# Folding the query weights in another association, and moving the turn of the maxima, in a fused cross-attention block

**Profiler page.** How to read it: one execution, slowest core, us unless ns; L and a number is a source line. 1 busy time by engine, 2 the same in 40 slices (tenths; PEclk the granted TensorE clock), 3 DMA queues, 4 the chain that set the end, 5 groups by cost and what they waited for, 6 DMA issues and landing times.

```text
span 177.4 us, 4745 instructions
## 1 busy us (share of the span) xinstructions
PE 171.2 (97%) x1800; PEld 149.9 (85%) x1800; DVE 134.4 (76%) x310; ACT 125.6 (71%) x242; POOL 89.1 (50%) x74
## 2 busy tenths in 40 slices
PE   7989999999999999999999999999989999999992
PEld 5777788889889898898988989898759999999991
DVE  3589877896798788779679878897863687777863
ACT  3658788987898888888788888899789432333310
POOL 0378656556664486644666546665586411111210
PEclk9999999999999999999999999999999999999999
DMA  6965133458315424332531511321400000010003
GB/s 167 292 162 155 36 74 104 110 139 267 101 34 145 115 78 121 101 111 55 166 97 38 150 32 30 107 58 32 108 5 0 4 0 30 30 33 30 0 6 118
DMA packets 10278, 15.25 MB, mean 86 GB/s; under 512 B 1552, under 2 KB 5136, under 8 KB 10256
## 3 DMA queue, kind: packets, MB, share of 16 engines
q1 hardware_dynamic: 10256, 14.95, 30.4%
HBM read 9.63 MB, written 1.05 MB: 60 GB/s over the span
## 4 chain that ended last, share of the span: by engine, by line
PE 83%; ACT 5%; DVE 4%; DMA 3%; issue 2%; SPq 2%; DVEq 0%; ACTq 0%
PE ps_t L839 29%; PE ps_a L839 21%; PE ps_c L839 17%; PE ps_s L839 9%; DMA kvp<-kv_tables_dram 3%; PE ps_s L933 2%; SPq L252 2%; PE ps_t L959 1%; PE ps_s L959 1%; ACT p_f L484 1%; ACT p_hi L501 1%; PE ps_t L1138 1%; DVE y L817 1%; PE ps_t L972 1%; DVE xt_lo L610 1%
## 5 line engine op out<-in xcount | busy, mean ns | idle before, releaser
L407 POOL TENSOR_TENSOR p_lo<-p_f,p_hi 128x1024 f16<-128x1024 f32 x32 | 68.5, 2140 | 44.9 <-ACT p_hi L501 44.9
L672 DVE TENSOR_REDUCE mx<-ps_s 128x2 f32<-128x512 f32 x64 | 44.1, 690 | 12.8 <-PE ps_s L839 11.7
L484 ACT ACTIVATE p_f<-ps_t 128x1024 f32<-128x1024 f32 x32 | 32.7, 1023 | 6.6 <-PE ps_t L839 6.5
L501 ACT ACTIVATE p_hi<-ps_t 128x1024 f16<-128x1024 f32 x32 | 32.8, 1026 | 0.0
L665 DVE TENSOR_TENSOR q_hl<-ps_a,q_hl 64x256 fp32r<-64x256 f32 x64 | 27.0, 422 | 2.6 <-ACT q_hl L448 1.3
L839 PEld LDWEIGHTS ps_c<-v_hi,p_hi 128*128 128x128 f16 x256 | 23.7, 98 | 6.2 <-issue 4.0
L839 PE MATMUL ps_s<-k_hi,q_hl 128*128 128x256 f32 x128 | 28.0, 303 | 0.1
L839 PE MATMUL ps_c<-v_hi,p_hi 128*128 128x65 f16 x256 | 26.9, 196 | 0.3 <-DVE cx L682 0.2
L839 PE MATMUL ps_c<-v_lo,p_hi 128*128 128x64 f16 x256 | 26.7, 193 | 0.0
L839 PE MATMUL ps_c<-v_hi,p_lo 128*128 128x65 f16 x256 | 26.7, 193 | 0.0
L839 PE MATMUL ps_t<-q_hl,k_hi 128*128 128x512 f32 x64 | 25.8, 403 | 0.0
(11 more groups left out here) (141 smaller groups left out, 377.2 us busy)
## 6 DMA issues: line engine op xcount, KB each, us to landing
q_hm<-q_hl SPq DMA_DIRECT2D x32, 128.0 KB, 2.2
wo<-w_o_dram SPq DMA_DIRECT2D x8, 320.0 KB, 3.2
f1w<-w_f_dram SPq DMA_DIRECT2D x8, 288.0 KB, 3.2
wq<-w_q_dram SPq DMA_DIRECT2D x8, 256.0 KB, 3.5
out_dram<-y SPq DMA_DIRECT2D x8, 128.0 KB, 1.7
x_sb<-x_rows_dram SPq DMA_DIRECT2D x2, 256.0 KB, 3.9
wkr<-w_kr_dram SPq DMA_DIRECT2D x8, 64.0 KB, 2.5
x_sb<-x_rows_dram SPq DMA_DIRECT2D x1, 512.0 KB, 7.0
```

Of the source, the lines that this page charges most:

```text
L407: nc.gpsimd.tensor_tensor(p_lo[:, b].rearrange("p j h s -> p (j h s)"), p_f32[:, b % 2, :], p_hi[:, b].rearrange("p j h s -> p (j h s)"), ...
L484: nc.scalar.activation(p_f32[:, b % 2, :], scores_t, ACT.Exp)
L501: nc.scalar.activation(p_hi[:, b].rearrange("p j h s -> p (j h s)"), scores_t, ACT.Exp).then_inc(phi_set, 1)
L672: nc.vector.tensor_reduce(mx[:, b, 2 * h:2 * h + 2], ps_s[:, h, :].rearrange("p (c l) -> p c l", c=SC), AX_X, ALU.max).then_inc(max_set, 1)
```

**Old kernel.**

- median of 3 runs: 179.74 us (178.65 to 179.86)
- the profiled execution, its own time: 179.31 us
- its span in the profile: 177.4 us
- granted TensorE clock, mean: 0.998
- PE matmul busy: 171.2 us (97%)
- PE weight loads busy: 149.9 us (85%)
- DVE busy: 134.4 us (76%)
- ACT busy: 125.6 us (71%)
- POOL busy: 89.1 us (50%)
- chain that ended last: PE 83%, ACT 5%, DVE 4%, DMA 3%, issue 2%, SPq 2%

**Reference program.**

```python
B, S, L = (2, 128, 128)   # as called: B 4, S 256, L 256
DIM_Q, H, K, D_C, D_CQ, R = (256, 16, 128, 64, 192, 64)
q_hk = (hidden_q @ Wq.T).reshape(b, s, H, K)
q_big = jnp.einsum('bshk,hkq->bshq', q_hk, w_kc_q)
kv_rope = kv_c * cos[None] + _rotate_half(kv_c) * sin[None]
q_r = jnp.einsum('bshq,hqr->bhsr', q_big, W_qr)
k_r = jnp.einsum('bld,hdr->bhlr', kv_rope, W_kr)
scores = jnp.einsum('bhsr,bhlr->bhsl', q_r, k_r)
attn = jax.nn.softmax(scores, axis=-1)
ctx_c = jnp.einsum('bhsl,bld->bhsd', attn, kv_rope)
ctx_lat = jnp.einsum('bhsd,hkd->bshk', ctx_c, w_kc_kv)
out = ctx_lat.reshape(b, s, H * K) @ Wo.T
# x = x + tanh(g_xattn) * attention(layernorm(x), ctx)
# x = x + tanh(g_ffn) * (layernorm(x) @ (weight * scale).T + bias)
```

**Patch.** The product kc_q^T·W_qr·W_kr·Wq of each head is taken in another order, with the first product turned. Before: G = kcq·wqr (128 x 64 per head), then G^T·Wq (64 x 256 per head), then that turned with W_kr. After: G^T (64 x 128 per head, the heads one above the other), then G·W_kr for both heads in one product with the block-diagonal `wkr` (128 x 128), then Wq^T with the result. The loads of `wq` and `wkr` change places, ScalarE's copy between the second and third product has 128 columns where it had 256, and the transpose of the maxima is issued ahead of the queries in all steps but those in which `short` holds.

```diff
+        SHORT = (STEPS - 6, STEPS - 5, STEPS - 4, STEPS - 2)
@@ sync: the first loads; the reloads change places in the same way
+            load(wkr[:], w_kr[0], wkr_in)
+            load(kvp[:, 0:KV_1], kv_tables[:, 0:KV_1], kvp_in[0])
             load(wq[:], w_q[0], wq_in)
-            load(kvp[:, 0:KV_1], kv_tables[:, 0:KV_1], kvp_in[0])
-            load(wkr[:], w_kr[0], wkr_in)
@@ scalar
-            def fold_mt(p):
+            def fold_gk(p):
                 wait(act, f2_done, p + 1)
-                nc.scalar.activation(mt_sb[:], ps_w(p, 2)[:, 0:DM], ACT.Copy).then_inc(mtsb_set, 1)
+                nc.scalar.activation(gk_sb[:], ps_w(p, 2)[:, 0:P], ACT.Copy).then_inc(gk_set, 1)
@@ tensor, fold_1
-                for h in range(2):
-                    for c in range(2):
-                        ins = mm(ps_w(p, 1)[:, R * h:R * h + R], kcq[:, c, h, :], wqr[:, c, h, :], c == 0, c == 1)
+                for c in range(2):
+                    for h in range(2):
+                        ins = mm(ps_w(p, 1)[R * h:R * h + R, 0:K], wqr[:, c, h, :], kcq[:, c, h, :], c == 0, c == 1)
@@ fold_2
-                wait(pe, wq_in, 16 * (p + 1))
-                for h in range(2):
-                    ins = mm(ps_w(p, 2)[R * h:R * h + R, 0:DM], g_sb[:, R * h:R * h + R], wq[:, h, :], True, True)
-                ins.then_inc(f2_done, 1)
+                wait(pe, wkr_in, 16 * (p + 1))
+                mm(ps_w(p, 2)[:, 0:P], g_sb[:], wkr[:], True, True).then_inc(f2_done, 1)
@@ fold_3
-                wait(pe, mtsb_set, p + 1)
-                wait(pe, wkr_in, 16 * (p + 1))
+                wait(pe, gk_set, p + 1)
+                wait(pe, wq_in, 16 * (p + 1))
                 for c in range(IC):
-                    ins = mm(ps_w(p, 3)[:, P * c:P * c + P], mt_sb[:, P * c:P * c + P], wkr[:], True, True)
+                    for h in range(2):
+                        ins = mm(ps_w(p, 3)[:, P * c + DC * h:P * c + DC * h + DC], wq[:, h, P * c:P * c + P],
+                                 gk_sb[:, DC * h:DC * h + DC], True, True)
@@ step
+                    short = (p <= NP - 3 and b == 3) or g in SHORT
+                    if looks_1 and not short:
+                        turn_maxima(p1, b1)
                     if is_at_most(p, NP - 2) or b + 3 < B:
                         queries_next(p + (b + 3) // B, (b + 3) % B)
-                    if looks_1:
+                    if looks_1 and short:
                         turn_maxima(p1, b1)
```

More of the change, by code:

```diff
@@ L106, in flamingo_kernel @@
         g_sb = sb("g_sb", [P, P])
-        mt_sb = sb("mt_sb", [P, DM])
+        gk_sb = sb("gk_sb", [P, P])
         m_hi = sb("m_hi", [P, 2, IC, P], F32R)
@@ L197, in flamingo_kernel @@
             "ctt_done", "o_done", "xt2_done", "ffn_done"))
-        xthi_set, khi_set, g_set, mtsb_set, mhi_set, nhi_set = (sem(n) for n in (
-            "xthi_set", "khi_set", "g_set", "mtsb_set", "mhi_set", "nhi_set"))
+        xthi_set, khi_set, g_set, gk_set, mhi_set, nhi_set = (sem(n) for n in (
+            "xthi_set", "khi_set", "g_set", "gk_set", "mhi_set", "nhi_set"))
         qhi_set, phi_set, mxt_set = (sem(n) for n in ("qhi_set", "phi_set", "mxt_set"))
@@ L284, in _ @@
             reload(f1w[:], w_f1[1], f1_done, 1, f1w_in)
-            reload(wq[:], w_q[1], f2_done, 1, wq_in)
-            reload(wkr[:], w_kr[1], f3_done, 1, wkr_in)
+            reload(wkr[:], w_kr[1], f2_done, 1, wkr_in)
+            reload(wq[:], w_q[1], f3_done, 1, wq_in)
             load(gate[:], gates.partition_broadcast(P), gate_in)
@@ L289, in _ @@
             reload(f1w[:], w_f1[2], f1_done, 2, f1w_in)
-            reload(wq[:], w_q[2], f2_done, 2, wq_in)
+            reload(wkr[:], w_kr[2], f2_done, 2, wkr_in)
             copy_queries(0, 1)
@@ L294, in _ @@
             put_maxima(0, 1)
-            reload(wkr[:], w_kr[2], f3_done, 2, wkr_in)
+            reload(wq[:], w_q[2], f3_done, 2, wq_in)
             copy_queries(0, 3)
@@ L303, in _ @@
             put_maxima(1, 0)
-            reload(wq[:], w_q[3], f2_done, 3, wq_in)
+            reload(wkr[:], w_kr[3], f2_done, 3, wkr_in)
             copy_queries(1, 2)
@@ L314, in step @@
                     if b == 0 and is_at_most(p, NP - 3):
-                        reload(wkr[:], w_kr[p + 2], f3_done, p + 2, wkr_in)
+                        reload(wq[:], w_q[p + 2], f3_done, p + 2, wq_in)
                     if b == 0:
@@ L323, in step @@
                     if b == 2 and is_at_most(p, NP - 4):
-                        reload(wq[:], w_q[p + 3], f2_done, p + 3, wq_in)
+                        reload(wkr[:], w_kr[p + 3], f2_done, p + 3, wkr_in)
             for p in range(1, NP):
@@ L492, in exps @@
                     if is_at_most(p, NP - 3):
-                        fold_mt(p + 2)
+                        fold_gk(p + 2)
                     elif p == NP - 1:
@@ L522, in _ @@
             nc.scalar.activation(warm[:, 1:2], eps[:], ACT.Tanh)
-            fold_mt(0)
+            fold_gk(0)
             turned_high(0)
@@ L530, in _ @@
             turned_high(1)
-            fold_mt(1)
+            fold_gk(1)
             normal_tile(4)
@@ L854, in fold_2, with fold_3 @@
                 wait(pe, g_set, p + 1)
+                wait(pe, wkr_in, 16 * (p + 1))
+                mm(ps_w(p, 2)[:, 0:P], g_sb[:], wkr[:], True, True).then_inc(f2_done, 1)
+            def fold_3(p):
+                wait(pe, gk_set, p + 1)
                 wait(pe, wq_in, 16 * (p + 1))
-                for h in range(2):
-                    ins = mm(ps_w(p, 2)[R * h:R * h + R, 0:DM], g_sb[:, R * h:R * h + R], wq[:, h, :], True, True)
-                ins.then_inc(f2_done, 1)
-            def fold_3(p):
-                wait(pe, mtsb_set, p + 1)
-                wait(pe, wkr_in, 16 * (p + 1))
                 for c in range(IC):
-                    ins = mm(ps_w(p, 3)[:, P * c:P * c + P], mt_sb[:, P * c:P * c + P], wkr[:], True, True)
+                    for h in range(2):
+                        ins = mm(ps_w(p, 3)[:, P * c + DC * h:P * c + DC * h + DC], wq[:, h, P * c:P * c + P],
+                                 gk_sb[:, DC * h:DC * h + DC], True, True)
                 ins.then_inc(f3_done, 1)
@@ L911, in folded @@
                 if 1 <= b and 0 <= p <= NP - 3:
-                    wait(pe, (None, g_set, mtsb_set, mlo_set)[b], p + 3)
+                    wait(pe, (None, g_set, gk_set, mlo_set)[b], p + 3)
             def scores_t(p, b):
```

**After the run.** New time over old: 0.9884, so faster.

The kernel after the change takes 177.19 us (median of 4 runs, 176.99 to 177.69) beside 179.44 us for the kernel before on the same chip; the ratio is 0.9884, 95% interval 0.9839 to 0.9928. A second measurement of the same change, on another occasion with 12 runs, gave 178.08 us beside 179.43 us, ratio 0.9927 (0.9899 to 0.9954). One of the 12 took 555.46 us; it counts as slow and is left out of the ratio, and nothing here explains it. So the change is faster, by 0.7 to 1.2 per cent.

A forecast was written before the change was run, and what follows sets the result against it. The prediction took TensorE to bound the kernel wherever the change acts; 1.3 us from the folds and 0.8 us from the turn made about 2.1 us saved, so 177.7 us, range 176.4 to 179.3 us.

The forecast's parts named there:

- Folding: In each pair's three folds: 1.64 us of chain against 1.86, 0.22 saved per pair, 1.3 us over six pairs.
- The first fold costs 0.58 us: In each pair's first fold: eight instructions alternating between two array halves over 128 columns take 0.58 us, before 0.84.
- The turn covers a bare float32 weight load: Ahead of the first query matmul: up to 0.08 us saved in 18 steps, at most 1.4 us, 0.8 counted.
- The strongest way to slower: Turn ahead of queries: TensorE waits 0.25 us for late maxima in most of 18 steps, 4 us lost, 181.5; held unlikely.
- Nothing gained at the start: Folds of the two pairs at the start: counted as nothing, since that stretch waits for a DMA.

**Why the prediction was right, and in which steps not.**

The prediction was 177.7 us (176.4 to 179.3) for a kernel of 179.74 us; measured were 177.19 beside 179.44, and 178.08 beside 179.43 in a second measurement. Sign and range hold in both, and the forecast gain of 2.1 us lies between the measured 2.25 and 1.35; that it comes so near to the first is partly luck, since 0.73 us of the first is an early start that did not come again. The main cause is TensorE's order getting shorter in the repeated steps, where TensorE follows TensorE without a wait: a pair of heads takes 14.42 us and no longer 14.80. It has two parts that add up once each is in its right place. With the new folds alone a pair took 14.58 us and the kernel 178.44 beside 179.46 us; with the old folds and the turn moved, its exception behind their shortest fold, a pair took 14.63 and the kernel 178.56 beside 179.43. The two savings, 0.22 and 0.17 us per pair, make 0.39, and the change has 0.38. Over five pairs that is 1.9 us, and 0.46 us of it is lost again where the repeated steps begin.

- *Folding, 0.22 us per pair, from forms seen in the trace of before.* Right: 0.21 on the chain (1.65 against 1.86 us), 0.22 by the length of a pair. Each form cost what its twin in the kernel before had cost: 0.22 us for two instructions with 128 columns of weights and 128 streamed, half of the 0.44 that four of them had cost, and 0.84 for eight with 128 columns of weights and 64 streamed. Too large was the count: six pairs, 1.3 us. Five pairs in the middle gave 1.1 us, and the folds of the pair in the opening gave nothing: with the new folds alone step 0 to step 4 took 14.42 us, with the old ones 14.22. In that stretch the third fold, 0.84 and no longer 0.44 us, stands on the chain right ahead of step 4.
- *The first fold costs 0.58 us because its matmuls alternate between two halves of the array.* The number was right (0.59), and so was counting the streamed columns; the alternation is no part of the reason. With the loops exchanged, so that each head's matmuls follow each other, the fold took 0.59 us again. What fits all forms is the longer of two things per instruction, the load of the weights and the stream: with 128 columns of weights an instruction took 0.84/8 = 0.105 us whether it streamed 64 columns (old first and new third fold), and 0.44/4 = 0.11 when it streamed 128. With 64 columns of weights and 128 streamed it takes 0.59/8 = 0.074, and with 256 streamed 0.58/4 = 0.145. That the load is the longer of the two is a reading of these rows; no run changed it by itself. The Trainium skill, page "TensorE: Matmul & The Clock Gate", section "LDWEIGHTS (loading the stationary operand)", gives the time of a weight load in ns as its columns divided by 1.2. Worked out from that, as an estimate, 128 columns take 107 ns and 64 take 53. The trace agrees for 128 columns, with 0.105 us per instruction; for 64 columns no run here shows it, since by the reading above the stream is the longer there.
- *The values behind the folds were left out.* They take 0.84 us behind a fold with 64 columns of weights and 0.73 behind one with 128. The change makes the first fold narrow and the second wide, so 0.1 us is lost and 0.1 won. The Trainium skill, page "TensorEngine Tiling (Array Packing)", section "Key Properties", says that changing the tiling mode drains the engine; the 0.1 us in the trace would agree, though no run isolates it.
- *The turn covers a bare float32 weight load, at most 0.08 us in each of 18 steps, 0.8 counted.* The size was right: the queries behind a turn take 0.71 to 0.75 us of the chain and no longer 0.78, 0.03 to 0.07 in each of three steps of a pair, 0.16 us per pair by the length of a pair, so about 0.8 over five pairs. It pays only there: from step 24 to step 31 both kernels take 22.6 us, although the turn moves in some of those steps too. The place was wrong. The first query matmul takes 0.35 us in the records, where it took 0.36, beside 0.28 of the others, and 0.19 us to the next one, where it took 0.20; its load is as bare as before. What gets shorter are the scores, which stood behind the turn and now stand behind the queries. First the kernel before, then the kernel after:

```profile
84.17 0.48 PE L839 MATMUL ps_s<-k_hi,q_hl 128*128 128x256 f32 x2
```

```profile
82.00 0.35 PE L840 MATMUL ps_a<-xt_hi,m_hi 128*128 128x256 f32 x1
82.19 0.28 PE L840 MATMUL ps_a<-xt_lo,m_hi 128*128 128x256 f32 x1
...
82.78 0.41 PE L840 MATMUL ps_s<-k_hi,q_hl 128*128 128x256 f32 x2
```

A reading that fits is that before two 128-column loads lay bare, that of the queries behind the values and that of the scores behind the short turn, and that one of them is left when the turn stands ahead of the queries. No run separates it from others.
- *The strongest way to slower, that the turn waits for the reduction of the maxima.* It is real, and which step waits depends on the folds. With the old folds and the exception placed as in the change, the weight load of the turn waited 1.5 us in 7 places (the kernel before has one of them, 0.2 us) and the kernel took 180.28 us, ratio 1.0056; with the exception moved to the step behind the old third fold (0.44 us) that wait was gone and it took 178.56. The new association makes the second fold the shortest (0.22 us), and the change keeps the turn behind the queries in the step after it; the new folds without that exception were not run. The prediction took the danger for small without looking at the length of the piece ahead of each turn.
- *The same wait at the entry was missed.* The first repeated step has no exception. In the chain of the kernel after, VectorE is on the path there, and its product `cx` (the values times the reciprocals of the row sums) stands between its two reductions of maxima, where in the middle of the kernel it stands behind the second:

```profile
32.07 0.69 DVE mx L673
...
32.88 0.42 DVE cx L683
...
33.34 0.42 DVE q_hl L666
...
34.23 0.70 DVE mx L673
...
34.98 0.27 PE ps_s L934
```

From step 3 to step 4 it takes 3.93 us; the folds alone need 3.69 and the kernel before 3.47. So the turn costs 0.24 us there, and the folds 0.22. With the old folds the same stretch took 3.93 us where the first repeated step had no exception and 3.49 where it had one. An exception for this step in the full change was not tried.

- *Nothing gained at the start, since that stretch waits for a DMA.* This holds, and the early start of the first execution of after, 0.73 us and a third of its gain, is for the most part chance. With the new folds alone step 0 started 0.14 us later than before, and in the second execution of the full change 0.19 us earlier. In all eight executions with a trace step 0 starts 11.9 to 12.1 us behind the first matmul on the second load of `f1w` (288 KB, the operands of the first fold). That matmul starts at 11.67 us in the first execution of after and at 12.20 to 12.69 in the seven others. It needs two things, that load and the work behind the reduction over `kvp`, and the later one decides. In five of the eight executions TensorE waited for the load, 0.88 us in the second execution of after; in the three others, the kernel before and the first execution of after among them, the matmul comes 2.8 to 2.9 us behind the start of that reduction. The kernel before, the first and the second execution of after:

```profile
12.37 1.11 PE L839 MATMUL ps_t<-f1w 96*128 96x64 f32 x8
```

```profile
11.67 0.66 PE L840 MATMUL ps_t<-f1w 96*64 96x128 f32 x8
```

```profile
12.39 0.66 PE L840 MATMUL ps_t<-f1w 96*64 96x128 f32 x8 [0.88 <-DMA f1w<-w_f_dram]
```

So the first execution of after started early because both loads landed early: its reduction began at 8.91 us, that of the kernel before at 9.50. In the second execution of after it began at 8.69, the earliest of all, and nothing came of it, as `f1w` was late. Putting off one load of 256 KB, meant to bring `kvp` sooner, changed nothing in the kernel's time (ratio 0.9999). The three executions with new folds and moved turn together started step 0 at 23.74 to 24.28 us, the five others at 24.36 to 24.61; a small gain of the change at the start is not excluded by that.

What the change itself gives is better read from the middle. Five pairs at 0.38 us less the 0.46 at the entry are 1.4 us, where the prediction had 2.1, and the second measurement has 1.35 us (178.08 beside 179.43).

One cost was neither foreseen nor isolated. The change puts the reload of `wq` (256 KB) in a pair's first step where that of `wkr` (64 KB) was, and in the second pair it falls together with three more loads (`wo`, `ffn_raw` and `rowo`, 0.8 MB). The timeline of the sync engine in the kernel after:

```profile
37.38 0.58 SPq L253 DMA_DIRECT2D wq<-w_q_dram  x1
...
38.97 0.43 SPq L253 DMA_DIRECT2D rowo<-rows_o_dram  x1
39.59 0.64 SPq L277 DMA_DIRECT2D q_hm<-mxt  x1
```

By the kernel the transposed scores of the step behind it wait for the landing of the small copies, which are queued last. In the second execution of the full change the chain has this in front of them:

```profile
44.14 0.55 issue
44.69 1.18 PE ps_t L840 x4
```

The four executions with the new folds have gaps of 0, 0.11, 0.55 and 1.40 us at this place, the four with the old ones none. From step 4 to step 8 the second execution of the full change took 15.18 us and the first 14.41, so the gap and what follows it cost 0.8 us there. That the burst is the reason was not tested by a run of its own.

**What to carry to other kernels.**

Where TensorE follows TensorE, price a change by the forms that the trace already has: columns of weights and columns streamed, counted per instruction, and give the narrower operand to the weights when both orders compute the same. When a producer and its consumer stand at a fixed distance in a hand-written order, the shortest piece between them decides; after every change of those pieces look again at which step is the short one, since an exception in the wrong step turned 0.9 us of gain into 0.8 of loss. Take a part that sits in the landing of the first loads for the change's only when a second execution shows it.

**What the runs showed of the hardware.**

- A float32 matmul with 128 columns of weights costs the same for 64 and for 128 streamed columns, 0.105 and 0.11 us per instruction; with 64 columns of weights and 128 streamed it costs 0.074. Whether 96 or 128 rows are used makes no difference at 128 columns of weights and 64 streamed (0.84 us for eight either way). The order of the two halves of the array makes no difference (0.59 us both ways).
- A small float32 transpose of 4 columns of weights, put between float16 and fp32r matmuls, takes 0.11 us of the chain in either place. Ahead of the queries it leaves their first matmul as it was (0.19 us to the next one, before 0.20), and the scores' first two matmuls take 0.41 us and no longer 0.48; 0.03 to 0.07 us are saved in all.
- In four executions of kernels that queue copies of 128 and 2 KB behind about 1.1 MB of loads, TensorE stood for 0, 0.11, 0.55 and 1.40 us ahead of matmuls that by the kernel wait for such copies. That the loads are the reason is not shown.
- The first matmul on a load of 288 KB in the opening started at 11.67 us in one execution and at 12.39 in another of the same kernel, and the rest of the kernel shifted with it.
